# A selective scan on four engines: four of sixteen products with C go to ScalarE by way of transposes, eight of the products u*B to GpSimd

### Which function is being tuned?

```python
proj = hidden_states @ in_proj_w
x, z = jnp.split(proj, 2, axis=-1)          # 1024 channels each
xc = silu(conv4(x))
ssm_p = xc @ x_proj_w.T                     # dt_r (32), Bm (16), Cm (16), rms-normalised
dt = softplus(dt_r @ dt_proj_w.T + dt_bias)
def step(h, inp):                           # 16 states n for each channel
    x_t, dt_t, B_t, C_t = inp
    h = jnp.exp(dt_t[..., None] * A) * h + dt_t[..., None] * B_t[:, None, :] * x_t[..., None]
    return h, jnp.einsum('bdn,bn->bd', h, C_t)
y = (ys + D_param * xc) * silu(z)
out = y @ out_proj_w.T
```

### What does the change do?

In the first three blocks the steps 1, 4, 7 and 10 of a turn no longer have their product with C made by GpSimd. TensorE transposes the state in four 128x128 pieces into PSUM (tokens then lie on the partitions), ScalarE copies each piece out with C as its scale per partition, and TensorE transposes the pieces back while adding them into the bank of y. For this, C is turned once per block into a small tile of columns. GpSimd forms u*B for eight steps (4, 5 and 8 to 13) instead of four. The fourth block stays with four and with no turned states. z is projected later in the turn, into the bank that x uses, which leaves a bank for the turned states; the two Silu of a turn move to step 2 of the next turn. The opening does the four row tiles of block 0 first and then mixes the other row tiles with the x part of block 0 and the step sizes of the first turn, in the order of the string `OPENING` (x is a slot of the row tiles, s one of the x part, q, r, c, d are the chain to the first step sizes); its buffers get four slots instead of two. The core of the diff:

```diff
+OPENING = "sxxsxssxsxsxssxsxsxssxsxsxsssxsqxrxxcdxx"
 RING = 4
 HC_RING = 8
 Y_LAG = 2
 Z_LATE = 9
-POOL_DRIVES = (4, 5, 12, 13)
-NPD = len(POOL_DRIVES)
+DRIVES_FIRST, DRIVES_LAST = (4, 5, 8, 9, 10, 11, 12, 13), (4, 5, 12, 13)
+TURNED = (1, 4, 7, 10)
+SCALE_LAG = 5
+BACK_LAG = 3
...
+def weighed(T, k=0, count=0):
+
+    return ahead_of(T, NS - len(TURNED), NS) + sum(n not in turned(k) for n in range(count))
+
+
+def scaled(T, k=0, count=0):
+
+    return ahead_of(T, len(TURNED), 0) + sum(n in turned(k) for n in range(count))
+
+
+def hc_slot(k, par, n):
+
+    return (weighed(par if k < LAST else LAST * MT, k, n)) % HC_RING
...
+                def turn_c(k):
+
+                    if k == LAST:
+                        return
+                    pe.wait_ge(s.bc_sb, k + 1)
+                    for c in range(TB):
+                        mm = pe.matmul(ps[:, PCT, c * NS:c * NS + NS], bcT[RK:NX, c * P:c * P + P],
+                                       keep.ident[RK:NX, RK + NS:NX], start=True, stop=True)
+                    mm.then_inc(s.ctr, 1)
...
                     def add_state(n):
-                        pe.wait_ge(s.hc, T * NS + n + 1)
-                        pe.matmul(ps[:, PY, :], keep.ident[:], hc[:, n % HC_RING, :],
+                        if n in turned(k):
+                            return
+                        pe.wait_ge(s.hc, weighed(T, k, n + 1))
+                        pe.matmul(ps[:, PY, :], keep.ident[:], hc[:, hc_slot(k, par, n), :],
                                   start=False, stop=(n == NS - 1)).then_inc(s.ys, 1)
+
+                    def turn_state(n):
+
+                        pe.wait_ge(s.h, T * NS + n + 1)
+                        if from_on(T, 1) or n > TURNED[0]:
+                            pe.wait_ge(s.cs, scaled(T, k, n))
+                        for c in range(TB):
+                            mm = pe.matmul(ps[:, PT, c * P:c * P + P], hs[:, n % RING, c * P:c * P + P], keep.ident[:],
+                                           start=(c == 0), stop=(c == TB - 1), is_transpose=True, skip_group_check=True)
+                        mm.then_inc(s.ht, 1)
+
+                    def add_turned(n):
+
+                        pe.wait_ge(s.cs, scaled(T, k, n + 1))
+                        for c in range(TB):
+                            mm = pe.matmul(ps[:, PY, c * P:c * P + P], ct[:, c * P:c * P + P], keep.ident[:],
+                                           start=False, stop=False, is_transpose=True, skip_group_check=True)
+                        mm.then_inc(s.yt, 1)
...
                         if last and px and n == 12:
+                            turn_c(k + 1)
                             step_sizes(T + 1, 0, True, px)
...
+                        if n in turned(k):
+                            turn_state(n)
...
+                        if n - BACK_LAG in turned(k):
+                            add_turned(n - BACK_LAG)
...
+                start(first_block, x2_tile, early, {"q": lambda n: mean_square(-1), "c": lambda n: turn_c(0), "d": lambda n: step_sizes(0, 0, True, True)})
...
+                def keep_c(k):
+
+                    if k == LAST:
+                        return
+                    act.wait_ge(s.ctr, k + 1)
+                    act.activation(c_cols[:, k % 2, :, :].rearrange("p c n -> p (c n)"), ps[:, PCT, 0:TB * NS], ACT.Copy).then_inc(s.ctk, 1)
+
+                def scale_turned(k, T, n):
+
+                    if n == TURNED[0]:
+                        act.wait_ge(s.ctk, k + 1)
+                    act.wait_ge(s.ht, scaled(T, k, n + 1))
+                    if from_on(T, 1) or n > TURNED[0]:
+                        act.wait_ge(s.yt, scaled(T, k, n))
+                    for c in range(TB):
+                        done = act.activation(ct[:, c * P:c * P + P], ps[:, PT, c * P:c * P + P], ACT.Copy,
+                                              scale=c_cols[:, k % 2, c, n:n + 1])
+                    done.then_inc(s.cs, 1)
...
-                        if k == LAST and m and n == 2:
-                            silu_z(k, T - 1)
-                            act.preload_act_table_set("natural_log_exp_and_others")
+                        if not first and n == 2:
+                            silus(k, m - 1, 1 - par)
...
-                        if n == (10 if last else 14):
+                        if last and px and n == 10:
                             silus(k, m, par)
...
+                            if n - SCALE_LAG in turned(k):
+                                scale_turned(k, T, n - SCALE_LAG)
...
-                            pool.wait_ge(s.h, T * NS + n + 1)
...
-                                pool.wait_ge(s.ys, T * NS + n + 1 - HC_RING)
-                            pool.tensor_tensor(hc[:, n % HC_RING, :], hs[:, n % RING, :], bcb[:, NS + n, :],
-                                               ALU.mult).then_inc(s.hc, 1)
-                            if n + RING in POOL_DRIVES:
+                            if n not in turned(k):
+                                pool.wait_ge(s.h, T * NS + n + 1)
+                                if from_on(T, 1) or weighed(0, k, n) >= HC_RING:
+                                    pool.wait_ge(s.ys, weighed(T, k, n) + 1 - HC_RING)
+                                pool.tensor_tensor(hc[:, hc_slot(k, par, n), :], hs[:, n % RING, :], bcb[:, NS + n, :],
+                                                   ALU.mult).then_inc(s.hc, 1)
+                            if n + RING in pool_drives(k):
...
-                            if n % 2 and n + 1 < NS and n + 1 not in POOL_DRIVES:
+                            if n % 2 and n + 1 < NS and n + 1 not in pool_drives(k):
...
-                            if n >= RING or from_on(T, 1):
-                                dve.wait_ge(s.hc, T * NS + n + 1 - RING)
+                            if n - RING in turned(k):
+                                dve.wait_ge(s.ht, scaled(T, k, n + 1 - RING))
+                            elif n >= RING:
+                                dve.wait_ge(s.hc, weighed(T, k, n + 1 - RING))
+                            elif from_on(T, 1):
+                                dve.wait_ge(s.hc, weighed(T) + n + 1 - RING)
...
+                def first_block():
+
+                    for t in range(TB + 1):
+                        if t < TB:
+                            mask_rows(t)
+                            first_stats(t)
+                        if 1 <= t < TB:
+                            first_apply(t - 1)
+                    second_stats(0)
+                    first_apply(TB - 1)
+                    for t in range(1, TB):
+                        second_stats(t)
+                        second_apply(t - 1)
+                    second_apply(TB - 1)
```

More of the change, by code:

```diff
@@ L1000, in col, with pool_drives, turned, ahead_of @@
     return t[:, m:m + 1] if isinstance(m, int) else t[:, ds(m, 1)]
[L1003 to L1010, removed]
+def pool_drives(k):
+    return DRIVES_FIRST if k < LAST else DRIVES_LAST
+def turned(k):
+    return TURNED if k < LAST else ()
+def ahead_of(T, first, last):
+    if not isinstance(T, int) or T <= LAST * MT:
+        return T * first
+    return LAST * MT * first + (T - LAST * MT) * last
+def by_pool(T, k=0, count=0):
+    return ahead_of(T, len(DRIVES_FIRST), len(DRIVES_LAST)) + sum(n in pool_drives(k) for n in range(count))
+def by_vector(T, k=0, count=0):
+    return ahead_of(T, NS - len(DRIVES_FIRST), NS - len(DRIVES_LAST)) + sum(n not in pool_drives(k) for n in range(count))
+def weighed(T, k=0, count=0):
[4 more added lines that the diff above has]
+    return (weighed(par if k < LAST else LAST * MT, k, n)) % HC_RING
 def scan_weights(nc, ctx, t):
@@ L1069, in scan_stage, with soft_of @@
         dts = sb("dts", [P, 2, BLK])
-        soft = keep.rows
+        def soft_of(first):
+            return sz if first else keep.rows
         wxr = room[:, 0:2 * KC * P].rearrange("p (a c n) -> p a c n", a=2, n=P)
@@ L1169, in turns, with start, pad_of, acc_of @@
             turn(k, MT - 1, 1)
[L1171 to L1177, removed]
+        def start(first_block, x2_tile, step, more):
+            first_block()
+            walk(OPENING, {"x": lambda n: x2_tile(TB + n), "s": lambda n: step(*divmod(n, 4)), **more})
+        def pad_of(k, m, par):
+            if k < 0 and m // 2 % 2:
+                return hc[:, 2 * par:2 * par + 2, :].rearrange("p a n -> p (a n)")[:, 0:BLK + CONV - 1]
+            return pad[:, par, :]
+        def acc_of(k, m, par):
+            return (yo if k < 0 and m // 2 % 2 else acc)[:, par, :]
         def x_bank(m):
@@ L1296, in broadcast @@
                         row = (i % 2) * NS + n
+                        if j == 0:
+                            if i % 2:
+                                sp.wait_ge(i1.up, n + ROWS_AT_ONCE)
+                            else:
+                                sp.wait_ge(x2_store[n // ROWS_AT_ONCE], 16)
+                                sp.wait_ge(i1.xn, n + ROWS_AT_ONCE)
```

(79 more changed lines are left out.)

224 lines of the change are left out of this document (113 added, 111 removed).

### What did one profiled run look like?

One profiled execution on the slowest core, in us unless ns is written; L12 is line 12 of the kernel. 1 busy time (PEld: TensorE's weight loads), 2 busy tenths in 40 slices (PEclk: granted clock), 3 DMA queues, 4 the chain that ended last, 5 costly groups with the idle time before them and its releaser, 6 DMA issues. The chain is left out here.

```text
span 2184.4 us, 28918 instructions
## 1 busy us (share of the span) xinstructions
PE 1906.2 (87%) x7500; PEld 813.9 (37%) x7500; DVE 1682.3 (77%) x2483; ACT 1237.9 (57%) x2576; POOL 988.6 (45%) x775
## 2 busy tenths in 40 slices
PE   5899999999999879847988888888888888888895
PEld 2344444344444335423333333333333333333442
DVE  6678578567776337596999999998999889899542
ACT  2266665555665722146667656665767656666453
POOL 1000000000000011132999889998999887777321
PEclk9799999999999989978999999999999999999998
DMA  7254253341542232024101040005000341110400
GB/s 188 52 86 86 49 93 72 62 85 38 86 75 62 78 121 70 10 77 183 53 21 30 23 186 29 24 24 222 26 28 24 114 148 34 49 39 30 130 25 20
DMA packets 105513, 155.70 MB, mean 71 GB/s; under 512 B 15182, under 2 KB 69198, under 8 KB 101151
## 3 DMA queue, kind: packets, MB, share of 16 engines
q1 hardware_dynamic: 105375, 154.08, 26.2%
HBM read 119.47 MB, written 34.08 MB: 70 GB/s over the span
## 5 line engine op out<-in xcount | busy, mean ns | idle before, releaser
L1872 POOL TENSOR_TENSOR hc<-hs,work 128x512 f32<-128x512 f32 x512 | 672.4, 1332 | 137.2 <-DVE hs L2062 124.8
L1496 PE MATMUL ps<-hc,identity 128*128 128x512 f32 x1024 | 544.4, 636 | 94.3 <-POOL hc L1872 87.7
L1764 ACT ACTIVATE ps<-dts,na 128x512 f32<-128x512 f32 x512 | 346.2, 683 | 181.2 <-DVE hs L2062 179.3
L531 ACT ACTIVATE probs<-ps 128x512 f32<-128x512 f32 (+1 forms) x608 | 316.6, 577 | 222.8 <-PE ps L421 134.5
L1496 PEld LDWEIGHTS ps<-hc,identity 128*128 128x128 f32 x1024 | 185.7, 197 | 416.2 <-POOL hc L1872 260.6
L2062 DVE TENSOR_TENSOR_SCAN hs<-ps,state,dbx 128x512 f32<-128x512 f32 x256 | 318.2, 1270 | 16.4 <-ACT ps L1764 13.9
L2062 DVE TENSOR_TENSOR_SCAN hs<-ps,dbx 128x512 f32<-128x512 f32 x256 | 304.4, 1210 | 15.9 <-ACT ps L1764 7.5
L721 POOL TENSOR_TENSOR t_sin<-q_swap,cos_sin 128x512 f32<-128x512 f32 x32 | 41.6, 1301 | 601.0 <-DVE q_swap L608 601.0
L645 DVE TENSOR_REDUCE mx<-ps 128x1 f32<-128x512 f32 (+3 forms) x432 | 271.4, 666 | 35.7 <-PE ps L385 19.7
L2036 DVE TENSOR_TENSOR dbx<-ps,work 128x1024 f32<-128x1024 f32 x192 | 231.0, 1203 | 12.0 <-ACT ps L1655 12.0
L385 PE MATMUL ps<-k,q 96*128 96x512 bf16 (+3 forms) x768 | 228.5, 337 | 8.9 <-DVE mx L645 5.3
(11 more groups left out here) (201 smaller groups left out, 2479.4 us busy)
## 6 DMA issues: line engine op xcount, KB each, us to landing
work<-bc_d SPq DMA_DIRECT2D x32, 1024.0 KB, 14.6
weights<-in_w_in SPq DMA_DIRECT2D x64, 256.0 KB, 2.7
split_parts<-parts SPq DMA_DIRECT2D x32, 384.0 KB, 5.1
k<-split_parts SPq DMA_DIRECT2D x96, 128.0 KB, 4.5
q<-split_parts SPq DMA_DIRECT2D x96, 128.0 KB, 4.4
y_d<-yo SPq DMA_DIRECT2D x32, 256.0 KB, 2.1
weights<-in_w_qkv SPq DMA_DIRECT2D x8, 768.0 KB, 4.7
probs<-in_L_attn_x SPq DMA_DIRECT2D x4, 1024.0 KB, 12.2
```

What stands on the lines that cost most here:

```text
L531: act.activation(probs[:, j % 2, h:h + heads, hi - w:hi], st_ps[u % SLOTS][:, 0:heads * w].rearrange("p (x n) -> p x n", x=heads), ACT.Exp ...
L1496: pe.matmul(ps[:, PY, :], keep.ident[:], hc[:, n % HC_RING, :], start=False, stop=(n == NS - 1)).then_inc(s.ys, 1)
L1764: act.activation(ps[:, PDA + DA_SLOT[n], :], dts[:, par, :], ACT.Exp, scale=col(na, m, n)).then_inc(s.da, 1)
L1872: pool.tensor_tensor(hc[:, n % HC_RING, :], hs[:, n % RING, :], bcb[:, NS + n, :], ALU.mult).then_inc(s.hc, 1)
```

### How fast was the old version?

| What | Value |
|---|---|
| Time, median of 3 runs | 2193.57 us |
| The profiled execution's own time | 2186.21 us |
| Its span in the trace | 2184.4 us |
| PE busy | 1906.2 us (87%) |
| DVE busy | 1682.3 us (77%) |
| ACT busy | 1237.9 us (57%) |
| POOL busy | 988.6 us (45%) |
| First scan instruction of block 0, 1, 2 starts at | 1025.0, 1264.5, 1508.1 us |
| Opening of this stage begins at | about 925.7 us |

### What was predicted before the run?

VectorE no longer bounds; GpSimd and TensorE stand above 27 us a turn. Saving 31 us over 24 turns and about 9 in the opening, minus about 1 at each of three edges, gives 2157 us, 8 in 10 between 2130 and 2190.

### What happened to the run time?

The kernel now needs 0.91% more time.

The kernel became slower: 2210.06 us (median of 4 runs, 2209.33 to 2214.97) against 2192.75 us (4 runs as well), a ratio of 1.0091 with a 95% interval of 1.0077 to 1.0106. That is about 20 us more by the ratio and 17.3 by the medians, where 36 us less had been forecast. The change is small, but its interval is clear of 1. The execution that was profiled took 2214.97 us, the longest of the four, and the one of before 2186.21, so their 29 us of difference overstate it; 5.9 us of them lie in the stages ahead of the opening, which are not touched (the last but one of VectorE's instructions there began at 920.5 us before and at 926.4 after). The scan is therefore read by itself. The table gives the time between VectorE's gate products (y times silu(z), one a turn), from the first of block 0 to the last of block 0, then from last to last.

A forecast was written before the change was run, and what follows sets the result against it.

The forecast's parts named there:

- That VectorE binds before, and that the change takes 2.4 us a turn of its work away: Scan, first three blocks: VectorE sets the pace; losing two double products u*B of 1.2 us each leaves about 26.7 us.
- That the waits between four nearly full engines would leave a turn of 28.6 us: First three blocks: short waits leave a turn near 28.6 us, 1.3 us less, or 31 us over 24 turns.
- That VectorE's other work keeps its durations: First three blocks: VectorE's turn changes only by two double products, from 29.1 to about 26.7 us; no other change counted.
- ScalarE's sum: First three blocks: sixteen scaled 128x128 copies add at most 6.2 us a turn to ScalarE's 18.4 to 20.5.
- TensorE's sum: First three blocks: four additions dropped, 4.2 us, 32 transposes gained, 6.0 us; 27.8 us a turn instead of 26.0.
- The opening, 9 us: Before the first scan: moving the chain to the first step sizes between remaining row tiles gives back about 9 us.
- The block edges, 1 us each on top of the turns: Three block edges: the turned C adds a copy ahead of the step sizes, about 1 us each.
- The strongest way to slower: TensorE frees state slots late; stalling VectorE over 2.9 us a turn ends near 2200 us; slower overall had chance 0.12.

### Why was the prediction wrong?

- **That VectorE binds before, and that the change takes 2.4 us a turn of its work away: right in direction, too large, and wrong in block 1.** Before, VectorE was busy for 168.72 of 172.26 us in six turns of block 0. After, its busy time had fallen by 1.7 us a turn there, by 1.9 in block 2 and not at all in block 1 (234.21 us after, 233.68 before).
- **That the waits between four nearly full engines would leave a turn of 28.6 us: the step that failed.** A turn of block 0 went from 28.7 to 30.0 us. (The forecast had put the turn of before at 29.9 us, since it spread the longer one at the block's edge over all eight, and expected 1.3 us less.) It summed busy time for each engine and took the joint effect as small. What sets the turn in blocks 0 and 2 is a ring that goes through three engines, one after another: GpSimd's run of products up to u for the next turn, then ScalarE's copy of u, an exponential, the four copies of a turned state, two exponentials and both Silu between two table loads, then VectorE's scans 2 to 4, which let GpSimd begin again. ScalarE waited 4.80 us a turn for u and then made VectorE wait for the third exponential; no engine was full (GpSimd 165.11 of 180.04 us, ScalarE 143.28).
- **The main cause, shown:** ScalarE's stretch between the copy of u and the third exponential of a turn had become too long, and VectorE ran out of work behind it. With the two Silu made plain copies and their table loads gone, the changed kernel took 2187.34 us instead of 2210.06; with u formed one GpSimd operation earlier and nothing else changed, 2197.92; with both, 2177.61, at 28.1 us a turn in block 0 and GpSimd busy for 167.9 of 172 us. That the moved products alone are not the cause is shown by the kernel with turned states but only four products u*B on GpSimd: 2209.62 us, and 2193.08 without table loads. In block 1 the road through u did not bind (250.1 us, and 251.0 with u earlier), but ScalarE's stretch did: without table loads it took 242.9 us.
- **The moved Silu and the later z had no term in the forecast, and they are part of the cause.** With the new opening, the later z and the Silu in step 2 of the next turn, but neither turned states nor moved products, the kernel took 2193.50 us, 1.0017 of before, and blocks 0 to 2 took 703.2 us in its trace, against 692.7 before and 716.0 after. The turned states on top of it, with four products u*B, brought it to 2209.62 us: 16.1 us. The table loads existed before as well, but stood ahead of the copy of u; the new order put them behind it, into the ring.
- **That VectorE's other work keeps its durations: wrong in block 1.** A convolution tap (one of VectorE's three multiply-and-add steps of it in a turn) lasted 1.49 us there instead of 0.73, 18.2 us more in the block, against 19.2 us taken away with the doubles (VectorE's products u*B for two steps at once). With four products on GpSimd the tap was at 0.73 again. A tap that began just after a GpSimd product had begun took 1.79 us, one that began near a product's end 0.81; before the change the taps met GpSimd products too, and took 0.73 us because of when they began. The Trainium skill, "GPSIMD Engine Reference", section 1 (Specifications), says that GpSimd shares its SBUF interfaces with VectorE and contends with VectorE instructions of two SBUF inputs; a tap has two and was stretched, a double reads PSUM and SBUF and kept its 1.2 us.
- **ScalarE's sum (at most 6.2 us a turn more): right as a bound.** Sixteen copies took 4.5 us. **TensorE's sum: a little high**, 0.15 us a transpose and not 0.19, 4.9 us a turn instead of 6.0. Where this work stands in each engine's order mattered more than these sizes.
- **The opening, 9 us: mis-sized; it gave 2.2.** From VectorE's last instruction but one of the stage ahead to the first scan it took 102.3 us instead of 104.5. The chain was moved between row tiles, but it ended as late, and VectorE waited for it again, as its timeline in the last 25 us ahead of the first scan shows:

```profile
1014.25 0.74 DVE L2176 SCALAR_TENSOR_TENSOR bcT<-ps,nw,sz 32x512 f32<-32x512 f32 x1 [5.19 <-ACT sz L1716]
...
1024.51 0.69 DVE L2079 SCALAR_TENSOR_TENSOR dts<-ps,sz 128x512 f32<-128x512 f32 x1 [6.88 <-ACT sz L1747]
1027.35 1.23 DVE L2186 TENSOR_TENSOR dbx<-ps,work 128x1024 f32<-128x1024 f32 x1 [2.14 <-ACT ps L1754]
```

- **The block edges, 1 us each on top of the turns: they measured 0.5, 1.5 and -1.3 us.** From one gate product (y times silu(z), one a turn) to the next across an edge it took 38.5 us instead of 36.7, 38.7 instead of 36.6, and 37.7 instead of 37.9. An ordinary turn of the same blocks had itself grown by 1.3, 0.6 and 1.1 us, and that part is taken off.
- **The strongest way to slower**, a stall of VectorE of over 2.9 us a turn by the wait for a turned state, with 2200 us, came near the time by luck. By the forecast's own terms 2.9 us on top of 26.7 make a turn of 29.6 us and about 2180 us in all; 2200 us would need 3.7. VectorE did idle for 3.6 us a turn of block 0, but the wait for a turned state was 2.7 of 20.2 us of its waits in six turns; the larger part went through u and ScalarE. With four products u*B on GpSimd the named wait was larger, 7.7 us in block 1, and 10.1 without table loads.
- **What stays open:** how much the moved Silu and z cost by themselves. By the medians the kernel with them and the new opening alone is 2.7 us slower than before, by its trace 10.5 us slower in blocks 0 to 2. The trace of before is of a quicker execution than most of its kernel (2186.21 us against a median of 2192.75), so the larger figure may be too high; and 2 us of gain from the opening may hide in the smaller. Open too is what the table loads cost before the change, since that kernel was not run without them. In block 0 VectorE idled for only 3.5 of 172 us before, so at most 0.6 us a turn could have been had there; in blocks 1 and 2 it idled for 9.7 and 12.0 us, and a part of that could have been theirs.

### What carries over to other kernels?

When several engines with fixed instruction orders are each above 80% busy, adding up busy time for each tells only the best case. Follow one value round the loop, here u, and add the stretch of each engine that it must pass, with everything that stands in front of it in that engine's order. What costs little in a slack place costs time in such a ring: here 2.9 us taken out of ScalarE's stretch made a turn 1.2 us shorter. Moving a block of work, like the two Silu here, is a change of its own and needs a term of its own. And before moving work to GpSimd, look at what VectorE begins while a GpSimd product runs: the taps here, instructions of two SBUF operands, took twice their time in one block and almost their old time in two, by the moment at which they began.

### What did the runs show of the hardware?

- A tap (scalar_tensor_tensor, 128x512 float32 from two SBUF tiles) took 0.73 us when no GpSimd product ran at its start, or one with up to 0.14 us left, also when another product began during it; that product then took 1.69 us instead of 1.27. A tap that began with 1.24 us of a running product left took 1.79 us, with 0.40 us left 0.94. The 128x1024 doubles, which read PSUM and SBUF, stayed at 1.20 us.
- The two table loads, 1.283 us each, cost 2.9 us together in ScalarE's stretch: 3.95 us from the start of the last copy that saves a state (1146.09) to the third exponential (1150.04) with them, 1.09 (1170.39 to 1171.48) without. The Trainium skill, "ScalarE: Activation LUTs", section "What ACT_TABLE_LOAD costs", has 1283 ns for the load, as here, and about 1.38 us of drain beside it, 2.66 in all for a switch; by that two switches would be an estimated 5.3 us, and the measured 2.9 decide.
- Four float32 transposes of 128x128 take 0.60 us on TensorE in these turns, and a scaled copy of such a piece from PSUM 0.364 us, 0.28 each when four follow one another.
